# Attention and feed-forward block on one core: normalisers as products with constants, later maxima for one head, causal mask added by VectorE

## The diff under test

The mask product on TensorE, which added the causal mask to the scores by a product of an identity and a mask tile in bf16, is taken out. VectorE adds an f32 mask tile to the last 128 columns of the scores in PSUM, ahead of the maximum (for a split tile ahead of the second half's). The normalisers of four tiles are computed by two tensor_scalar products with a constant each, not by one scalar_tensor_tensor with a table of constants, `z_up`, which goes. The weight maxima of head 2 are taken in slot 5 and no longer in slot 3; for every head the scales move from slot 10 to 9, the split of the q and k weights from 11 to 10, and that of the v and output weights from 13 to 11.

```diff
--- before.py
+++ after.py
@@ -11,7 +11,6 @@
 AX = mybir.AxisListType
 F32 = mybir.dt.float32
 F16 = mybir.dt.float16
-BF16 = mybir.dt.bfloat16
 U32 = mybir.dt.uint32
 WARM_UP = 24
 
@@ -97,7 +96,7 @@
 
     PLAN = {0: ("v", 0), 1: ("v", 1), 2: ("v", 2), 3: ("v", 3), 5: ("k", 0), 7: ("q", 0), 9: ("k", 1), 11: ("q", 1),
             12: ("k", 2), 13: ("q", 2), 14: ("k", 3), 15: ("q", 3)}
-    AMAX_SLOT, MAXIMA_OUT_SLOT, MAXIMA_IN_SLOT, SCALES_SLOT, WQK_SLOT, WVO_SLOT, LOAD_SLOT = 3, 4, 5, 10, 11, 13, 15
+    AMAX_SLOT, SCALES_SLOT, WQK_SLOT, WVO_SLOT, LOAD_SLOT = 3, 9, 10, 11, 15
     PROLOGUE = [("max", 0, 0), ("spread", 0, 0)] + [(m, c, 0) for c in range(NC) for m in "kq"]
 
     def planned(g):
@@ -120,6 +119,10 @@
 
     def weights_slot(g, slot):
         return exists(g) and g % QT == slot and head_of(g) + 2 < H
+
+
+    def maxima_slot(g, lag):
+        return weights_slot(g, AMAX_SLOT + lag + 2 * (head_of(g) == 0))
 
 
     S_BANKS = NC + 1
@@ -205,8 +208,7 @@
         z_hi = sb("z_hi", [P, 2, 2 * P], F16)
         z_lo = sb("z_lo", [P, 2, 2 * P], F16)
         ident32 = sb("ident32", [P, P], F32)
-        ident_b = sb("ident_b", [P, P], BF16)
-        mask_b = sb("mask_b", [P, P], BF16)
+        mask32 = sb("mask32", [P, P], F32)
         ones32 = sb("ones32", [P, P], F32)
         amax = sb("amax", [P, P], F32)
         top = sb("top", [P, 1], F32)
@@ -224,7 +226,6 @@
 
         row_sum = sb("row_sum", [P, 2, 4], F32)
         row_rec = sb("row_rec", [P, 4], F32)
-        z_up = sb("z_up", [P, 4, 4], F32)
         out_scale = sb("out_scale", [P, 4, 4], F32)
         stats = sb("stats", [P, QT, 6], F32)
         mean_var = sb("mean_var", [P, QT, 2], F32)
@@ -279,7 +280,7 @@
                 return m_ps[:, 0:D], m_ps[:, D:2 * D]
             return s_ps[:, i % 2, 0:D], s_ps[:, 2 + i % 2, 0:D]
 
-        CONSTS = 5
+        CONSTS = 4
         x_loaded = [sem(f"x_loaded{c}") for c in range(NC)]
         w_loaded = [sem(f"w_loaded{i}") for i in range(2)]
         f_loaded = [sem(f"f_loaded{i}") for i in range(2)]
@@ -317,11 +318,11 @@
         piece_lo_done = sem("piece_lo_done")
         scores_done = sem("scores_done")
         scores_half = sem("scores_half")
+        masked = sem("masked")
         max_done = sem("max_done")
         bias_ready = sem("bias_ready")
         exp_done = sem("exp_done")
         rec_done = sem("rec_done")
-        z_up_ready = sem("z_up_ready")
         out_scale_ready = sem("out_scale_ready")
         p_hi_ready = sem("p_hi_ready")
         p_lo_ready = sem("p_lo_ready")
@@ -415,9 +416,9 @@
                     sp.wait_ge(wv_lo_ready, head_of(g) + 3)
                     sp.wait_ge(wo_lo_ready, head_of(g) + 3)
                     load_weights(head_of(g) + 4)
-                if weights_slot(g, MAXIMA_OUT_SLOT):
+                if maxima_slot(g, 1):
                     maxima_to_dram(head_of(g) + 2)
-                if weights_slot(g, MAXIMA_IN_SLOT):
+                if maxima_slot(g, 2):
                     maxima_from_dram(head_of(g) + 2)
                 r = (g - QT + 2) // 2
                 if g % 2 == 0 and 2 <= r < R:
@@ -433,16 +434,15 @@
 
         @block.gpsimd
         def _(pool):
-            for m in (ident32, ident_b, mask_b):
+            for m in (ident32, mask32):
                 nc.gpsimd.memset(m[:, :], 0.0).then_inc(consts_zero, 1)
 
             nc.gpsimd.memset(ones32[:, :], 1.0).then_inc(consts_ready, 1)
             nc.gpsimd.memset(amax[:, :], 0.0).then_inc(consts_ready, 1)
-            pool.wait_ge(consts_zero, 3)
-            for m in (ident32, ident_b):
-                nc.gpsimd.affine_select(out=m[:, :], in_=m[:, :], compare_op=ALU.not_equal, fill=1.0, base=0,
-                                        pattern=[[-1, P]], channel_multiplier=1).then_inc(consts_ready, 1)
-            nc.gpsimd.affine_select(out=mask_b[:, :], in_=mask_b[:, :], compare_op=ALU.is_ge, fill=-3e38, base=0,
+            pool.wait_ge(consts_zero, 2)
+            nc.gpsimd.affine_select(out=ident32[:, :], in_=ident32[:, :], compare_op=ALU.not_equal, fill=1.0, base=0,
+                                    pattern=[[-1, P]], channel_multiplier=1).then_inc(consts_ready, 1)
+            nc.gpsimd.affine_select(out=mask32[:, :], in_=mask32[:, :], compare_op=ALU.is_ge, fill=-3e38, base=0,
                                     pattern=[[-1, P]], channel_multiplier=1).then_inc(consts_ready, 1)
 
             def normalise_chunk(c):
@@ -501,9 +501,6 @@
             wvo_lo_halves(0)
             wqk_lo_half(1)
             wvo_lo_halves(1)
-            for q in range(4):
-                for narrow, pair in enumerate((wide_pair(q), narrow_pair(q))):
-                    nc.gpsimd.memset(z_up[:, q, 2 * narrow:2 * narrow + 2], 1.0 / z_down(pair)).then_inc(z_up_ready, 1)
 
             def slot(g):
                 if weights_slot(g, WQK_SLOT):
@@ -618,11 +615,10 @@
                     ks = slice(b * BANK, b * BANK + w)
                     mm(s_ps[:, b0 + b, 0:w], q_hi[:, hp, tq], k_hi[:, hp, ks], start=True, stop=False)
                     mm(s_ps[:, b0 + b, 0:w], q_hi[:, hp, tq], k_lo[:, hp, ks], start=False, stop=False)
-                    last = mm(s_ps[:, b0 + b, 0:w], q_lo[:, hp, tq], k_hi[:, hp, ks], start=False, stop=(b < nb - 1))
+                    last = mm(s_ps[:, b0 + b, 0:w], q_lo[:, hp, tq], k_hi[:, hp, ks], start=False, stop=True)
                     if b == 1 and nb > 2:
                         last.then_inc(scores_half, 1)
-                w = cols - (nb - 1) * BANK
-                mm(s_ps[:, b0 + nb - 1, w - P:w], ident_b[:, :], mask_b[:, :], start=False, stop=True).then_inc(scores_done, 1)
+                last.then_inc(scores_done, 1)
 
             def values(q, narrow, a, b):
 
@@ -975,6 +971,12 @@
 
             HALVES = list(itertools.accumulate(n_banks(g) > 2 for g in range(NG)))
 
+            def mask_diagonal(g, s_flat, w):
+
+                dve.wait_ge(scores_done, g + 1)
+                v.tensor_tensor(out=s_flat[:, w - P:w], in0=s_flat[:, w - P:w], in1=mask32[:, :], op=ALU.add).then_inc(masked, 1)
+                dve.wait_ge(masked, g + 1)
+
             def row_max(g):
                 w, pp, b0, h3 = (tile_of(g) + 1) * P, par(g), s_base(g), head_of(g) % 3
                 s_flat = s_ps[:, :, :].rearrange("p b n -> p (b n)")[:, b0 * BANK:b0 * BANK + w]
@@ -983,13 +985,13 @@
                 if split:
                     dve.wait_ge(scores_half, HALVES[g])
                     v.tensor_reduce(half_max[:, pp, 0:1], s_flat[:, 0:split], AX.X, ALU.max)
-                    dve.wait_ge(scores_done, g + 1)
+                    mask_diagonal(g, s_flat, w)
                     v.tensor_reduce(half_max[:, pp, 1:2], s_flat[:, split:w], AX.X, ALU.max).then_inc(max_done, 1)
                     dve.wait_ge(max_done, n + 1)
                     v.tensor_reduce(neg_max[:, pp:pp + 1], half_max[:, pp, :], AX.X, ALU.max, negate=True).then_inc(max_done, 1)
                     dve.wait_ge(max_done, n + 2)
                 else:
-                    dve.wait_ge(scores_done, g + 1)
+                    mask_diagonal(g, s_flat, w)
                     v.tensor_reduce(neg_max[:, pp:pp + 1], s_flat[:, 0:w], AX.X, ALU.max, negate=True).then_inc(max_done, 1)
                     dve.wait_ge(max_done, n + 1)
                 v.tensor_scalar(exp_bias[:, pp:pp + 1], neg_max[:, pp:pp + 1], c_score[:, h3:h3 + 1],
@@ -998,7 +1000,7 @@
             def accumulate(q, narrow):
                 count, pair = pv_count(q, narrow), (narrow_pair if narrow else wide_pair)(q)
                 dve.wait_ge(out_full, count)
-                dve.wait_ge(out_scale_ready, q + 1)
+                dve.wait_ge(out_scale_ready, 2 * q + 1 + narrow)
                 for i, t in enumerate(pair):
                     n = 2 * narrow + i
                     v.scalar_tensor_tensor(acc[:, t, :], o_ps[:, i * D:(i + 1) * D], out_scale[:, q % 4, n:n + 1], acc[:, t, :],
@@ -1024,10 +1026,10 @@
                 dve.wait_ge(exp_done, 4 * q + 4)
                 v.reciprocal(row_rec[:, :], row_sum[:, q % 2, :]).then_inc(rec_done, 1)
                 dve.wait_ge(rec_done, q + 1)
-                if q == 0:
-                    dve.wait_ge(z_up_ready, 8)
-                v.scalar_tensor_tensor(out_scale[:, q % 4, :], row_rec[:, :], c_out[:, head_of(4 * q) % 3:head_of(4 * q) % 3 + 1],
-                                       z_up[:, q % 4, :], ALU.mult, ALU.mult).then_inc(out_scale_ready, 1)
+                for narrow, pair in enumerate((wide_pair(q), narrow_pair(q))):
+                    at = slice(2 * narrow, 2 * narrow + 2)
+                    v.tensor_scalar(out_scale[:, q % 4, at], row_rec[:, at], c_out[:, head_of(4 * q) % 3:head_of(4 * q) % 3 + 1],
+                                    1.0 / z_down(pair), ALU.mult, ALU.mult).then_inc(out_scale_ready, 1)
 
             def slot(g):
                 if exists(g):
@@ -1049,7 +1051,7 @@
                 q = (g - PV_NARROW) // 4
```

(2 more changed lines are left out.)

## The program it belongs to

```python
def reference(x, W_K, W_Q, W_V, W_O, factors, bias):     # x: 1 x 2048 x 256, 16 heads of 128
    y = layernorm(x)
    k, q, v = (einsum('ihd,bpd->biph', W, y) for W in (W_K, W_Q, W_V))
    scores = einsum('biph,biqh->biqp', k, q)
    mask = tril(ones((pos, pos)))
    masked = scores * mask - 1e10 * (1.0 - mask)
    attn = softmax(masked / sqrt(d_head), axis=-1)
    z = einsum('biqp,biph->biqh', attn, v)
    x = x + einsum('df,bqf->bqd', W_O, z_flat)            # z_flat: heads side by side
    y = layernorm(x)
    return x + einsum('btd,rde->bte', y, factors) / sqrt(8) + bias
```

## Where the time went without the edit

| what | value |
| --- | --- |
| median of 3 runs | 1171.93 us (1170.44 to 1172.45) |
| profiled execution | 1170.65 us, its span 1168.9 us |
| granted TensorE clock, mean | 0.985 of full speed |
| TensorE busy | 1109.1 us, 95% |
| VectorE busy | 873.8 us, 75% |
| ScalarE busy | 763.4 us, 65% |
| GpSimd busy | 644.7 us, 55% |
| chain that ended last | PE 71%, DVE 12%, of which out_scale (L1029) 4% |
| normaliser product (L1029), 64 calls | 53.5 us in all, mean 836 ns, median 223 ns, longest 3637 ns |
| mask product (L625), 256 calls | 219 ns median from start to modelled end |
| TensorE's longest wait for an exponential | 5.6 us, near 57 to 63 us of the span; score products after it start every 0.43 us, later ones every 0.22 us |
| VectorE's wait for the weight load of head 2 | 3.44 us, ending at 57.20 us |

### Its profile

One profiled execution on the slowest core, in us unless ns is written; L12 is line 12 of the kernel. 1 busy time (PEld: TensorE's weight loads), 2 busy tenths in 40 slices (PEclk: granted clock), 3 DMA queues, 4 the chain that ended last, 5 costly groups with the idle time before them and its releaser, 6 DMA issues.

```text
span 1168.9 us, 23483 instructions
## 1 busy us (share of the span) xinstructions
PE 1109.1 (95%) x8859; PEld 780.8 (67%) x8859; DVE 873.8 (75%) x1849; ACT 763.4 (65%) x1113; POOL 644.7 (55%) x383
## 2 busy tenths in 40 slices
PE   5889999999999999999999999999999999999877
PEld 3457657676666767676676776767676676767656
DVE  5667767777787777778787777778777777777767
ACT  2667666666767666676767667766766776665651
POOL 4445656556556555655555556565564655554452
PEclk8989999999999999999999999999999999999999
DMA  3388789886878888787877878868788777786862
GB/s 130 68 159 157 140 165 158 139 154 132 147 147 142 148 137 156 143 153 132 142 150 148 149 142 155 136 134 152 144 150 147 132 139 135 133 139 118 138 109 80
DMA packets 586912, 162.95 MB, mean 139 GB/s; under 512 B 576560, under 2 KB 582832, under 8 KB 586800
## 3 DMA queue, kind: packets, MB, share of 16 engines
q1 hardware_dynamic: 586800, 161.45, 76.3%
HBM read 16.65 MB, written 2.13 MB: 16 GB/s over the span
## 4 chain that ended last, share of the span: by engine, by line
PE 71%; DVE 12%; issue 6%; ACT 5%; DMA 4%; POOL 2%; SPq 0%; POOLq 0%; DVEq 0%; ACTq 0%
PE m_ps L556 11%; PE z_ps L649 8%; PE s_ps L619 8%; PE z_ps L651 8%; PE z_ps L650 8%; PE s_ps L621 8%; PE s_ps L620 8%; PE m_ps L565 5%; DVE out_scale L1029 4%; DMA ptw_lo<-p_lo 3%; DVE acc L1004 2%; ACT prob L820 2%; PE o_ps L667 2%; PE o_ps L669 2%; PE o_ps L668 2%
## 5 line engine op out<-in xcount | busy, mean ns | idle before, releaser
L486 POOL TENSOR_TENSOR p_lo<-prob,p_hi 128x1280 f16<-128x1280 f32 (+15 forms) x256 | 573.5, 2250 | 480.9 <-ACT p_hi L812 480.9
L820 ACT ACTIVATE prob<-s_ps,exp_bias,c_score 128x1280 f32<-128x1280 f32 (+15 forms) x256 | 322.6, 1260 | 173.2 <-DVE exp_bias L995 173.2
L812 ACT CAST p_hi<-prob 128x1280 f16<-128x1280 f32 (+15 forms) x256 | 280.0, 1094 | 2.1
L619 PE MATMUL s_ps<-k_hi,q_hi 128*128 128x512 f16 (+3 forms) x640 | 223.4, 349 | 9.3 <-ACT prob L820 7.8
L649 PE MATMUL z_ps<-ptw_hi,v_hi 128*128 128x256 f16 x832 | 224.8, 270 | 6.7 <-DMA ptw_lo<-p_lo 6.7
L985 DVE TENSOR_REDUCE half_max<-s_ps 128x1 f32<-128x1024 f32 x128 | 156.1, 1220 | 100.1 <-PE s_ps L621 100.1
L650 PE MATMUL z_ps<-ptw_lo,v_hi 128*128 128x256 f16 x832 | 224.9, 270 | 0.0
L620 PE MATMUL s_ps<-k_lo,q_hi 128*128 128x512 f16 (+3 forms) x640 | 223.3, 349 | 0.0
L651 PE MATMUL z_ps<-ptw_hi,v_lo 128*128 128x256 f16 x832 | 221.5, 270 | 0.0
L621 PE MATMUL s_ps<-k_hi,q_lo 128*128 128x512 f16 (+3 forms) x640 | 220.8, 349 | 0.0
L556 PE MATMUL m_ps<-xt,w_hi 128*128 128x512 f16 x480 | 123.2, 379 | 0.1
(11 more groups left out here) (120 smaller groups left out, 1870.1 us busy)
## 6 DMA issues: line engine op xcount, KB each, us to landing
w_raw<-in_weights SPq DMA_DIRECT2D x16, 512.0 KB, 4.6
maxima<-weight_maxima SPq DMA_DIRECT2D x15, 256.0 KB, 4.1
acc<-in_L_attn_x SPq DMA_DIRECT2D x4, 512.0 KB, 6.3
f_part<-in_L_ffn_factors SPq DMA_DIRECT2D x8, 256.0 KB, 3.7
ptw_hi<-p_hi SPq DMA_TRANSPOSE x128, 4.1
ptw_lo<-p_lo SPq DMA_TRANSPOSE x128, 4.0
ptn_hi<-p_hi SPq DMA_TRANSPOSE x128, 3.1
ptn_lo<-p_lo SPq DMA_TRANSPOSE x128, 2.7
```

Of the source, the lines that this page charges most:

```text
L486: nc.gpsimd.tensor_tensor(out=p_lo[:, at], in0=prob[:, at], in1=p_hi[:, at], op=ALU.subtract).then_inc(p_lo_ready, 1)
L619: mm(s_ps[:, b0 + b, 0:w], q_hi[:, hp, tq], k_hi[:, hp, ks], start=True, stop=False)
L812: nc.scalar.copy(p_hi[:, at], prob[:, at]).then_inc(p_hi_ready, 1)
L820: nc.scalar.activation(prob[:, row_columns(g)], s_ps[:, :, :].rearrange("p b n -> p (b n)")[:, b0 * BANK:b0 * BANK + w], ACT.Exp, bias=exp ...
```

## Measured

Slower: a run takes 8.0% more time than it did.

The changed kernel took 1265.05 us, the median of 4 runs (1260.29 to 1269.85), against 1172.16 us for the kernel before: a ratio of 1.0796 with a 95% interval of 1.0751 to 1.0841. It is 93 us slower; 34 us faster had been forecast. The profiled execution took 1260.29 us, with a span of 1258.5 us.

The account below looks back on a forecast made before the run. TensorE, busy 95% of the span, was taken to bound the kernel. The terms summed as 1171.9 - 17 - 14 - 6 + 4, about 1138 us, with 1126 to 1152 to hold it 8 times in 10.

Parts of the forecast that it names:

- the first term of the sum: Normalisers on VectorE: their long calls would go, and with them about 17 of TensorE's 20.4 us of waits for z_hi.
- head 2's wait: Head 2's maxima wait 3.44 us on VectorE for a weight load; taken two slots later, 6 us would be gained.
- 14 us saved on TensorE: The mask product leaves TensorE: 256 steps of 0.05 us each, about 14 us gained.
- about 4 returned: Each maximum comes some 0.35 us later, giving back about 4 us through waits for exponentials and transposes.
- The addition itself: VectorE's 256 mask additions of 128 columns: estimated at 0.29 us each, 74 us in all, without stalls.
- The strongest way to the other side: Mask additions in every maximum make VectorE's chain the pace: 0.1 us net per slot, about 1180 us; chance of slower 0.04.
- the prediction's other terms: Besides the normalisers: 14 us gained from the mask product, 6 from head 2's maxima, about 4 returned through later maxima.

## Review

### Why the prediction was wrong

**The main cause.** The kernel became 93 us slower because two more normalisers of each head are held by GpSimd's subtractions, some 3 us each, while TensorE waits for z_hi behind them, mostly 2.0 or 2.4 us each time. The instruction's line takes 149.8 us and not 53.5, and TensorE's wait for z_hi 89.4 us and not 20.4. With the four normalisers made by four one-column products, and all else of the change kept, no call took over 0.215 us and the kernel took 1159.03 us, 106 us less. About 20 us of the 93 at most were paid through a lower granted clock after the waits (below).

**The step that failed** was the first term of the sum: that the long calls would go, worth 17 us. They multiplied, from 18 to 49, and the wait for z_hi grew by 69 us. The prediction saw rightly that VectorE was held until GpSimd's two-input subtraction ended, and put it down to the old instruction's two tensors in SBUF. It then took the new instruction, one tensor with a scalar and a constant, for free, by the example of exp_bias. That example has one column and the new instruction has two; the width was not looked at. One column was never held: with four one-column products 172 of the 256 calls ran wholly inside a GpSimd subtraction, and the longest of all took 0.215 us. Of the two-column calls 44 began inside one with at least 0.3 us of it left, and all 44 were held, up to 3.6 us. A third case bears this out: the product that clamps four weight maxima, four columns in SBUF and two constants, takes 0.170 us when free. In the changed kernel it once took 1.83 us, ending 0.03 us after a GpSimd subtraction, and in the kernel with one-column normalisers, where it came while a subtraction ran, it was held in 13 of 15 calls, up to 1.60 us. The width alone is not what counts, though: the reciprocal of the four row sums, four columns in SBUF, ran wholly inside a subtraction 16 times in the changed kernel and never took over 0.169 us.

The Trainium skill, SBUF — State Buffer, section "Who interferes with whom", says that VectorE with two SBUF inputs, or in a mode that uses both ports, and GpSimd contend for one shared pair, and that the one that issues second is blocked for the whole of the other's instruction; it counts tensor_scalar among the operations that can enter such a mode. The traces agree with it for both forms: a held call of the new one ended at 448.72 us and the subtraction at 448.70, one of the old at 662.70 and the subtraction at 662.68. The Trainium skill, VectorE: DVE Perf Modes, section "Mode 2×_2P", asks for operands in SBUF whose outermost dimension over one is even, or odd and equal in source and destination; two and four columns have that and one column has none, and the measured tensor_scalar calls agree.

**One call became two.** In the second group of a head the old call started just ahead of GpSimd (421.48 against 421.56 us) and was free in 15 heads of 16. Of two calls the first still is, and the second comes 0.13 us later, inside the subtraction. With the two products alone the kernel took 1198.67 us, 27 us more than before. The prediction looked only at the holds that there were, and did not ask how narrowly the others were missed.

**The moved slots.** The prediction priced only head 2's wait, as 6 us to be gained. TensorE's long wait for an exponential did shrink (5.6 us to 2.4), and with the slots alone VectorE was 3.8 us ahead of before in slot 8; but in slot 9 it waited 4.9 us for the maxima of head 2 to come back from DRAM, and in slot 10 it was 2.4 us behind. So this term was gone within two slots. The slots also took the v and output weights out of slot 13, where ScalarE's work on them had kept GpSimd's subtraction 1.28 us behind the normaliser. With the slots alone the kernel took 1203.18 us, 32 us more, and the line of the normalisers 92.4 us.

**The mask.** The prediction had 14 us saved on TensorE and about 4 returned. Alone it saved 11.2 us of busy time, returned 8.4 as waits, and the kernel took 1169.49 us, 2 us less than before, not 10. The addition itself was sized right, 0.291 us against 0.29, and it was never held (at most 0.300 us in 256 calls, 113 of them wholly inside a GpSimd subtraction), as the prediction expected of an operand in PSUM. Beside the holds it cost 32 us (1233.39 without it, 1265.05 with it). Two things are seen in the profiled executions, which are 27 us apart. TensorE's waits grew by 13.5 us: those for z_hi over 2.0 us are 31 with the additions and 3 without, which fits additions that use up the slack in which part of each hold had hidden. And the granted clock fell from 0.986 to 0.970, which is worth 20 us at most; against both stand the mask products, 11.2 us, that left TensorE. That the longer waits brought the lower clock is likely by their order in time, but no run changed one without the other.

**The strongest way to the other side**, as the prediction named it, was VectorE and the chain of maximum, exponential and scores as the pace. It was not what happened: with the additions in every maximum and no held normaliser the kernel is 1.1% faster than before. The price of that rival does not come out either: 0.1 us in each of 256 slots is 26 us, which makes 1164 us on top of 1138 and 1198 on top of 1171.9, not 1180.

**What was right:** holds of the normalisers do cost TensorE's time. Taking them away alone, by one-column products in the kernel before, gave 21 us (1150.68 us) and took 18.1 us from the waits for z_hi, where the prediction had 17 for it. But the rest of the change brought nothing on top: with one-column products, the mask additions and the moved slots the kernel took 1159.03 us, 8 us more than with one-column products alone, where the prediction's other terms came to a gain of 16. TensorE's waits for exponentials are 15.3 us there and 7.8 without; which of the two parts costs the 8 us was not run.

### What to carry to other kernels

Before replacing a small instruction that is sometimes held by GpSimd, check the replacement's whole form, its column count too, against calls of the same form that ran while GpSimd was at work. Where two engines race in every round, an instruction more (here 0.13 us) or a task moved to another slot (here out of one that had kept the other engine 1.28 us behind) decides who waits, and the cost is up to the length of the other engine's instruction, not of the own. A tiny product ahead of what the bounding engine waits for should be in a form that can't be held: here four one-column products (0.58 us together) beat two of two columns (0.36 us together when free).

### What the runs showed of the hardware that was not expected

- A tensor_scalar with two f32 columns in SBUF is held by a running GpSimd subtraction up to 3.6 us; with one column it never was (0.202 to 0.215 us in 256 calls, 172 of them wholly inside such a subtraction). With four columns and two constants it was held in 13 of 15 calls. A reciprocal of four columns was not (at most 0.169 us, 16 calls wholly inside).
- Two such calls in a row start 0.13 us apart, and the first can be free while the second is held to the end of an instruction of GpSimd that began between them.
- Waits of over 2.0 us on TensorE were followed, though not each time (17 of 31 in the changed kernel), by some 3.4 us at the lower granted clock. In the same trace a wait of 2.38 us that ended at 449.6 us left the clock at 1.00 (449.6 to 456.0), and one of 2.38 us that ended at 669.0 was followed by a clock of 0.56 (669.1 to 672.5).
